# A graph network with two expert layers: first norms on another engine, four routing sets for three, the projection inside the experts' block, update weights on another queue

## The edit

In the first block ScalarE writes the normalised rows, one tile per instruction, with `X * rstd + (-mean * rstd)`; VectorE makes the statistics of the next group before that, and does the ranges of the edges after the third group's statistics. The clearing block behind it is gone; its semaphores are cleared later, by GpSimd in the second edge sum's block. The routing has four sets (9, 8, 4 and 4 tiles) for three (10, 10 and 5). The count of members in earlier tiles of a set, which VectorE added up tile by tile, comes from further matmuls with `ones` into the same bank; positions are found three tiles behind the set's last, not five. The bodies of `project` become functions called at the end of each engine's program in `update0`'s block, with one more wait on SyncE; `upper` stands in another buffer. In `update1` five loads of weights and biases are issued by ScalarE at the head of its program, and the first transposes stand ahead of the wait for `eW2`.

```diff
-                for g in range(NG):                              # VectorE, first block
-                    ...
-                    ln_stats(dve, st, tiles)
-                    dve.sem_inc(a_stats, 1)
-                    dve.wait_ge(a_std, g + 1)
-                    ln_apply(dve, st, tiles, HN[:, g * GRP:(g + 1) * GRP, :])
+                statistics(0)
+                for g in range(NG):
+                    shifts(g)                                    # reciprocal, -mean * rstd
+                    if g + 1 < NG:
+                        statistics(g + 1)
+                    if g == 1:
+                        ranges()
...
+                deviations(0)                                    # ScalarE, first block
+                for g in range(NG):
+                    act.wait_ge(a_shift, g + 1)
+                    for n in range(g * GRP, (g + 1) * GRP):
+                        if n == (g + 1) * GRP - 1 and g + 1 < NG:
+                            deviations(g + 1)
+                        nc.scalar.activation(HN[:, n, :], X[:, n, :], ACT.Identity, scale=r_b[:, n:n + 1], bias=r_a[:, n:n + 1]).then_inc(a_hn, 1)
...
-        end_phase()
...
-        SETS = [range(0, 10), range(10, 20), range(20, NT)]
+        SETS = [range(0, 9), range(9, 17), range(17, 21), range(21, NT)]
...
                 def rank(n, slot, use):                          # TensorE
                     for g, tiles in enumerate(SETS):
-                        if n == (min(tiles[-1] + 4, NT - 1)):
+                        if n == min(tiles[-1] + 2, NT - 1):
...
-                            nc.tensor.matmul(BANKS[7][:, 0:w], upto[:], OH1[:, tiles[0]:tiles[-1] + 1, :].rearrange("p t e -> p (t e)"), start=True, stop=False)
+                            nc.tensor.matmul(BANKS[7][:, 0:w], upto[:], members_of(b), start=True, stop=False)
+                            for t in range(1, len(tiles)):
+                                nc.tensor.matmul(BANKS[7][:, t * E:w], ones[:], members_of(b - t), start=False, stop=False)
                             nc.tensor.matmul(BANKS[7][:, 0:w], ones[:], CUM[:, 0:len(tiles), :].rearrange("p t e -> p (t e)"), start=False, stop=True).then_inc(c_rank, 1)
...
                             if g:                                # VectorE, members
                                 dve.wait_ge(c_rank, g)
-                                st(nc.vector.tensor_copy(before0[0], before0[len(SETS[g - 1])]))
+                            st(nc.vector.tensor_copy(CUM[:, 0:k, :], row(total0)))
                             st.wait()
-                            for t in range(1, k + 1):
-                                st(nc.vector.tensor_tensor(before0[t], before0[t - 1], OH1[:, a + t - 1, :], ALU.add))
+                            dve.sem_inc(c_mem, 1)
+                            if g + 1 < len(SETS):
+                                st(nc.vector.tensor_reduce(in_set, oh.rearrange("p t e -> p e t"), AX.X, ALU.add))
                                 st.wait()
-                            dve.sem_inc(c_mem, 1)
+                                st(nc.vector.tensor_tensor(total0, total0, in_set, ALU.add))
+                                st.wait()
...
-                        if n == min(tiles[-1] + 5, NT - 1):      # VectorE, positions
+                        if n == min(tiles[-1] + 3, NT - 1):
...
+                project_tensor(pe)                               # and so on each engine, behind experts0_...
+            sp.wait_ge(d_y, NS * E + 2 * NS + 1)                 # project_sync
...
-        with nc.Block() as block:
-            project(block)
...
-                clear(block, table_sems + f_sems + projected)
+                clear(block, table_sems + f_sems)
...
-                sp.dma_start(eW2s, io["L1_gnn_eW2"].rearrange("(c p) n -> p c n", p=P)).then_inc(u_w, 16)
-                rows_of(eb2s, "L1_gnn_eb2", u_w)
...
-                sp.dma_start(nW1s, io["L1_gnn_nW1"].rearrange("(c p) n -> p c n", p=P)).then_inc(v_w, 16)
-                sp.dma_start(nb1s, io["nb1_col"]).then_inc(v_w, 16)
...
-                sp.dma_start(nW2s, io["L1_gnn_nW2"].rearrange("(c p) n -> p c n", p=P)).then_inc(v_w, 16)
...
-                pe.wait_ge(u_w, 32)
                 turn_sums(0, 0)
+                pe.wait_ge(u_w, 32)
...
+                act.dma_start(eW2s, io["L1_gnn_eW2"].rearrange("(c p) n -> p c n", p=P)).then_inc(u_w, 16)
+                act.dma_start(eb2s, io["L1_gnn_eb2"].partition_broadcast(P)).then_inc(u_w, 16)
+                act.dma_start(nW1s, io["L1_gnn_nW1"].rearrange("(c p) n -> p c n", p=P)).then_inc(v_w, 16)
+                act.dma_start(nb1s, io["nb1_col"]).then_inc(v_w, 16)
+                act.dma_start(nW2s, io["L1_gnn_nW2"].rearrange("(c p) n -> p c n", p=P)).then_inc(v_w, 16)
```

More of the change, by code:

```diff
@@ L239, in build @@
         x_in = [phase_sem(f"x_in{g}") for g in range(NG)]
-        e_in, a_ready, a_stats, a_std, a_hn, a_st, a_const, a_mm = (
-            phase_sem(n) for n in ("e_in", "a_tail", "a_stats", "a_std", "a_hn", "a_st", "a_const", "a_dst_range"))
+        e_in, a_ready, a_stats, a_std, a_hn, a_st, a_const, a_mm, a_shift = (
+            phase_sem(n) for n in ("e_in", "a_tail", "a_stats", "a_std", "a_hn", "a_st", "a_const", "a_dst_range", "a_shift"))
         h0_out = phase_sem("h0_out")
@@ L258, in _ @@
                 sp.dma_start(gate_bs, io["L0_ffn_gate_b"].partition_broadcast(P)).then_inc(weights_in, 16)
[L259 to L262, removed]
+                for g in range(NG):
+                    sp.wait_ge(a_hn, GRP * (g + 1))
+                    sp.dma_start(H0.rearrange("(t p) d -> p t d", p=P)[:, g * GRP:(g + 1) * GRP, :],
+                                 HN[:, g * GRP:(g + 1) * GRP, :]).then_inc(h0_out, 16)
                 sp.wait_ge(h0_out, 16 * NG)
@@ L270, in _, with deviations @@
                 nc.scalar.preload_act_table(ACT.Sqrt)
-                with act.Fori(0, NG) as g:
-                    hold(act, a_stats, g + 1)
-                    nc.scalar.activation(std[:], mv[:, :, 1], ACT.Sqrt, bias=eps[:, 0:1]).then_inc(a_std, 1)
+                def deviations(g):
+                    act.wait_ge(a_stats, g + 1)
+                    nc.scalar.activation(r_c[:, g * GRP:(g + 1) * GRP], mv_h[:, g * GRP:(g + 1) * GRP, 1], ACT.Sqrt, bias=eps[:, 0:1]).then_inc(a_std, 1)
                 act.wait_ge(e_in, 16)
                 nc.scalar.activation(e_dst, dst_i, ACT.Copy)
-                act.wait_ge(e_conv, 32)
-                nc.scalar.activation(e_src, src_i, ACT.Copy)
+                deviations(0)
[5 more added lines that the diff above has]
+                        nc.scalar.activation(HN[:, n, :], X[:, n, :], ACT.Identity, scale=r_b[:, n:n + 1], bias=r_a[:, n:n + 1]).then_inc(a_hn, 1)
+                    if g == 0:
+                        act.wait_ge(e_conv, 32)
+                        nc.scalar.activation(e_src, src_i, ACT.Copy)
             @block.gpsimd
@@ L303, in _ @@
                 nc.vector.memset(ones_row[:], 1.0)
[L304 to L310, removed]
[L311 to L315 removed]
+                st = Steps(dve, a_st)
@@ L316, in _, with statistics, shifts @@
+                def statistics(g):
+                    tiles = range(g * GRP, (g + 1) * GRP)
+                    dve.wait_ge(x_in[g], 32 if g == NG - 1 else 16)
+                    for k, n in enumerate(tiles):
+                        st(nc.vector.bn_stats(stats[:, k, :], X[:, n, :]))
+                    st.wait()
+                    for k, n in enumerate(tiles):
+                        st(nc.vector.bn_aggr(mv_h[:, n, :], stats[:, k, :]))
                     st.wait()
                     dve.sem_inc(a_stats, 1)
+                def shifts(g):
+                    of = slice(g * GRP, (g + 1) * GRP)
@@ L318, in _, with ranges @@
                     dve.wait_ge(a_std, g + 1)
-                    ln_apply(dve, st, tiles, HN[:, g * GRP:(g + 1) * GRP, :])
+                    st(nc.vector.reciprocal(r_b[:, of], r_c[:, of]))
                     st.wait()
-                    dve.sem_inc(a_hn, 1)
+                    st(nc.vector.scalar_tensor_tensor(r_a[:, of], mv_h[:, of, 0], -1.0, r_b[:, of], ALU.mult, ALU.mult))
+                    st.wait()
+                    dve.sem_inc(a_shift, 1)
+                def ranges():
+                    dve.wait_ge(e_in, 16)
+                    nc.vector.tensor_reduce(lo_i[:], dst_i, AX.X, ALU.min).then_inc(a_mm, 1)
+                    nc.vector.tensor_reduce(hi_i[:], dst_i, AX.X, ALU.max).then_inc(a_mm, 1)
+                    nc.vector.tensor_scalar(mod_i, dst_i, P - 1, None, ALU.bitwise_and).then_inc(a_mm, 1)
+                    dve.wait_ge(a_mm, 3)
+                    nc.vector.tensor_copy(e_mod, mod_i)
+                    ranges_dve(dve)
@@ L323, in _ @@
+                statistics(0)
+                for g in range(NG):
+                    shifts(g)
[3 more added lines that the diff above has]
+                        ranges()
             @block.tensor
@@ L599, in build @@
```

(162 more changed lines are left out.)

121 lines of the change are left out of this document (removed).

## The program it belongs to

```python
edge_index = jnp.stack([src, dst])                       # 53125 edges, sorted by dst, 3125 nodes, D = 256
x = x + L0_gnn(layernorm(x), weight, src, dst, edge_weight)   # relu(segment_sum(w * (h @ W)[src], dst))
x = x + L0_ffn(layernorm(x), ...)    # top-1 of 8 experts, 256 -> 1024 -> 256, capacity 489
x = x + L1_gnn(layernorm(x), ...)    # m = relu([h[src], h[dst], attr] @ eW1 + eb1) @ eW2 + eb2
                                     # agg = segment_sum(m, dst); layernorm(h + MLP([h, agg]))
x = x + L1_ffn(layernorm(x), ...)    # top-2 of 8 experts, 256 -> 512 -> 256
# L0_ffn: pos = cumsum(one_hot(argmax logits)) decides which of an expert's rows a node takes
```

## Where the time went without the edit

| what | us |
|---|---|
| median of three runs | 2200.08 |
| the profiled execution, by its own timer | 2201.08 |
| its span in the trace | 2199.0 |

### Profiler output for the unedited kernel

How to read it: one execution, slowest core, us unless ns; L and a number is a source line. 1 busy time by engine, 2 the same in 40 slices (tenths; PEclk the granted TensorE clock), 3 DMA queues, 4 the chain that set the end, 5 groups by cost and what they waited for, 6 DMA issues and landing times. The chain is left out here.

```text
span 2199.0 us, 28035 instructions
## 1 busy us (share of the span) xinstructions
PE 1924.2 (88%) x5870; PEld 975.4 (44%) x5871; DVE 1091.5 (50%) x2354; ACT 674.8 (31%) x1151; POOL 1090.4 (50%) x1133
## 2 busy tenths in 40 slices
PE   1999999998875999699999999999969998399992
PEld 1433333333463666444333333333335556266662
DVE  6323323323350000186788888888854576334444
ACT  1433333333451222133333333333322211122220
POOL 2777777777412000153666666667621556512221
PEclk9655555555687999899999999999989999699996
DMA  4333333333434776188888888888866772222215
GB/s 147 103 100 103 101 102 102 101 102 101 158 106 155 268 265 248 49 286 302 253 243 246 243 247 243 245 243 246 243 176 172 174 148 64 44 62 67 62 59 189
DMA packets 185755, 360.82 MB, mean 164 GB/s; under 512 B 38603, under 2 KB 96287, under 8 KB 185303
## 3 DMA queue, kind: packets, MB, share of 16 engines
q0 software_dynamic: 63488, 188.31, 28.6%
q1 hardware_dynamic: 121848, 171.12, 25.4%
q10 hardware_dynamic: 351, 0.64, 0.1%
HBM read 257.00 MB, written 76.74 MB: 152 GB/s over the span
## 5 line engine op out<-in xcount | busy, mean ns | idle before, releaser
L528 PE MATMUL banks<-SCR 128*128 128x257 f32 x832 | 489.4, 698 | 46.0 <-ACT SCR L488 30.1
L1106 POOL DMA_INDIRECT SCR<-src_proj,src_items x416 | 399.3, 960 | 195.8 <-issue 87.8
L475 POOL DMA_INDIRECT SCR<-h_rows,src_items x416 | 409.7, 985 | 165.9 <-ACT SCR L488 74.6
L1193 PE MATMUL banks<-SCR 128*128 128x512 f32 x832 | 387.1, 608 | 3.9 <-DVE SCR L1154 3.9
L528 PEld LDWEIGHTS banks<-SCR 128*128 128x128 f32 x832 | 204.3, 304 | 330.6 <-ACT SCR L488 329.5
L1138 ACT ACTIVATE SCR<-SCR 128x1024 f32<-128x1024 f32 x208 | 219.9, 1057 | 360.9 <-DVE SCR L1167 360.9
L488 ACT ACTIVATE SCR<-SCR,w_items 128x256 f32<-128x256 f32 x416 | 211.2, 509 | 322.4 <-DMA SCR<-h_rows,src_items 320.6
L514 DVE TENSOR_TENSOR BIG<-BIG,banks 64x257 f32 x208 | 87.5, 421 | 356.7 <-PE banks L528 353.5
L1167 DVE TENSOR_TENSOR SCR<-SCR,banks 128x1024 f32<-128x1024 f32 x208 | 253.8, 1220 | 12.7 <-issue 4.0
L1193 PEld LDWEIGHTS banks<-SCR 128*128 128x128 f32 x832 | 150.4, 191 | 238.3 <-issue 157.9
L1204 PE MATMUL banks<-SCR,zeros 128*64 128x512 f32 x832 | 201.4, 605 | 0.0
(11 more groups left out here) (283 smaller groups left out, 2061.9 us busy)
## 6 DMA issues: line engine op xcount, KB each, us to landing
expert_in<-zeros SPq DMA_DIRECT2D x61, 512.0 KB, 11.2
BIG<-in_L_ffn_w SPq DMA_DIRECT2D x16, 1024.0 KB, 7.5
SCR<-in_attr_t SPq DMA_DIRECT2D x104, 128.0 KB, 3.6
SCR<-dst_proj SPq DMA_DIRECT2D x104, 128.0 KB, 4.5
BIG<-zeros SPq DMA_DIRECT2D x25, 512.0 KB, 4.0
XTRA<-BIG SPq DMA_DIRECT2D x92, 128.0 KB, 4.6
BIG<-in_L_ffn_W SPq DMA_DIRECT2D x16, 512.0 KB, 5.8
SCR<-expert_in SPq DMA_DIRECT2D x56, 128.0 KB, 2.0
```

Of the source, the lines that this page charges most:

```text
L475: nc.gpsimd.indirect_dma_start(out=rows0[:, n % R0, :], out_offset=None, in_=H0, in_offset=bass.IndirectOffsetOnAxis(ap=src_items[:, n:n + ...
L528: mm = nc.tensor.matmul(BANKS[slot][:, 0:257], S0[:, slot, t * P:(t + 1) * P], msg0[:, (slot * TPG + t) % NMSG, :], start=t == 0, stop=t = ...
L1106: nc.gpsimd.indirect_dma_start(out=f_rows[:, n % R1, :], out_offset=None, in_=PROJ, in_offset=bass.IndirectOffsetOnAxis(ap=src_items[:, n: ...
L1193: mm = nc.tensor.matmul(BANKS[t], f_cat[:, slot, t * P:(t + 1) * P], f_rhs[:, slot, :], start=True, stop=True)
```

## A guess before measuring

The prediction took the kernel as a row of stages split by barriers or full dependences, so earlier stage ends move everything behind. Savings of 7+10+5+3+1 = 26 us gave 2174 us, range 2163 to 2184.

## On the chip

Run time went down by 0.77%.

With the change the kernel takes 2183.78 us (median of four runs, 2180.93 to 2188.71) against 2201.22 us before in the same sitting: a ratio of 0.9923, 95% interval 0.9905 to 0.9941, so about 17 us less (13 to 21). The profiled execution took 2180.93 us, its span is 2179.2 us, 19.8 us less than before.

The account below looks back on a forecast made before the run.

Parts of the forecast that it names:

- First norms and the clearing block: First block: norms moved to ScalarE would give 5 us, the removed clearing block 2 us, together 7 us before the edge tables.
- the wait for rows of x: First block: VectorE's ranges were to move into this wait, part of the 5 us expected from the norms.
- Routing: Between tile loop and experts: four scatters instead of fifteen left behind the last positions, less added tile-loop work; 10 us saved.
- Projection in the experts' block: Between the experts' last store and first gather: the store's landing stays, the barrier goes, of 8.17 us waiting; 5 us saved.
- Fewer semaphore clears ahead of the update: Ahead of the update: about 27 fewer semaphore clears would save 1 us.
- Update weights on ScalarE's queue: Update's first hidden product, waiting 4.95 us for nW2: issue some 9 us earlier, on shared DMA engines, saves 3 us.
- The way named for a slower result: Experts: a quarter of their 240 us at half TensorE clock costs about 60 us, giving 2234 us; slower had chance 0.03.

## Afterwards

### Why the prediction was wrong in size, and where

The change made the kernel faster by about 17 us (ratio 0.9923, interval 0.9905 to 0.9941); 26 us were forecast, 2174 us for a measured 2183.78. The main cause of the gain is that four seams between stages became shorter, and that the stages behind them start sooner by as much and nearly keep their length: the two edge sums and the first experts took within 0.9 us of what they took before. In the pair of traces the seams gave 6.5 us ahead of the first edge sum, 8.2 in the routing, 3.1 between experts and projection and 1.6 ahead of the update, together 19.4 of 19.8 us.

- **First norms and the clearing block, 7 us forecast, 6.5 measured.** The size held. With the norms alone put back on VectorE, behind the ranges, the edge tables started 5.16 us later and the time was 2190.3 us (ratio 0.9955). One reading did not hold: the ranges were said to go into the wait for rows of x, but they stand between two rounds of statistics (16.24 to 22.18 us), and no wait for x is filled; the statistics could start at 7.14 us for 12.39, as the ranges had left their place.
- **Routing, 10 us forecast, 8.2 measured.** The mechanism was right: four scatters instead of fifteen are left behind the last positions, and the tail from the last logits to the first expert fell from 29.4 to 16.4 us. Mis-sized was the price of it in the tile loop: it grew by 4.8 us. The likely cause is 21 more small matmuls (42 rows of the trace, 7.4 us of TensorE's busy time) in an engine that was already busy 53 of 64 us; the fourth chain of VectorE steps was not tried apart from them. With the routing alone put back the first expert started 6.7 us later and the time was 2194.64 us (ratio 0.9972), the largest loss of any part.
- **Projection in the experts' block, 5 us forecast, 3.1 measured.** It was said that the last store's landing stays and the border goes. The landing did not stay: it went from 3.3 to 4.7 us, because the zeroing of the sums, which the border had kept behind it, now shares its DMA engines. Holding the zeroing back restored 3.3 us and gave the projection nothing, as the first gather, beside the zeroing, then took 4.3 us to land for 2.8. With the block alone put back the projection took 119.25 us instead of 115.97.
- **Fewer semaphore clears ahead of the update, 1 us forecast, 1.6 measured** (5.21 us before, 3.60 to 3.73 in all seven kernels with fewer). They were not put back alone.
- **Update weights on ScalarE's queue, 3 us forecast, 0.2 measured at the first hidden product, and no gain behind it shown.** This is the step that failed. It took the wait of 4.95 us for nW2 ahead of the first hidden product as a gate of the stage and expected 3 us of it back at the end; that the queues share the DMA engines was said, but priced too low.

  First, nW2 was issued 6.8 us sooner (9 were forecast; 17 transfers stood ahead of it before, not ten), but it took 14.0 us to land for 7.4. The weights and the edge sums' rows run on the same 16 DMA engines, busy 0.90 of that stretch before and 0.95 with the change; the rows now land later, and the first transposes went from 7.2 to 11.0 us from the block's start. The Trainium skill states the sharing, in "DMA: Bandwidth & Descriptors", section "Issuing engines are not separate DMA queues": transfers that ScalarE, SyncE and GpSimd start interleave on the same 16 engines, and starting them from several engines saves only issue time. The trace agrees: a transfer of 128 KB of those rows took 6.6 to 8.5 us by the medians, for 4.3 to 4.4 before.

  Second, the first hidden product is not the gate. With only 8 of the 128 partitions of the weights loaded it came 3.5 us sooner, but TensorE then waited 4.98 us for the rows of tile 4 and, at a granted clock of 0.50, the next products took 3.6 us for 1.9 before; the next group's first product gained 0.7 us, and the kernel took 2186.47 us. Before, with the change, with the weights back on SyncE and almost without them, the next group's first product came 28.9 to 29.6 us from the block's start; in four more kernels with the update of the change it came at 29.2 to 32.3. The wait for nW2 is the program's own besides: the first hidden product reads only nW1, but it waits for nW1, its bias and nW2 together.

The way named for a slower result, a fallen clock in the experts, did not come: they took 233.69 us for 233.46.

What stays open: by time alone only the routing is clear of the rest. With the norms, the projection or the weights put back the interval still overlaps the change's, and the four losses (6.5, 10.9, 8.3 and 4.7 us) add up to 30 us where the whole is 17, so they are no shares of it. The stages repeat better. In all profiles with the part in place the edge tables start at 36.4 to 37.3 us, the routing's stage takes 83.1 to 86.2 us and the projection 115.7 to 116.1; with the part put back they read 41.64, 91.56 and 119.25, within 1.5 us of before.

The weights are the open part. `update1`, from its first instruction to the second experts, took 294.3 us in the change's profile and 297.9 to 302.5 us in the five other profiles with the weights on ScalarE's queue, but 295.5 and 295.7 us in the two on SyncE's. The profiled run of the change was thus the shortest of its kind there, and it was the fastest of its four timed runs, which goes with a trace that shows 19.8 us where the median shows 17.4. So by the profiles the move may even have cost some 3 us; by the times, 2188.5 us with the weights put back on SyncE, it may have gained some. Neither is shown.

### What to carry to other kernels

A seam where the engines stand idle gave the end what was taken out of it here where the stage behind it started with the same work and nothing else moved into it; but a first gather that went out another 1.4 us sooner gave nothing, as it met the zeroing. So read the gap from the timeline, and look at what will run beside the earlier start. A wait on a transfer in a stretch where the DMA engines are nine tenths busy was not worth its length: another queue changed which transfer came late. Look for the next gate (here the rows of tile 4) before counting such a wait. Work moved off a chain onto an engine that is busy for five sixths of the loop must be priced in the loop.

### What the runs showed of the hardware

A wait of TensorE could cost twice. Eight rows of products of 128 x 256 took 1.89 us behind 1.47 us of idle time (granted clock 1.00), 3.36 us behind 2.86 us (0.60 on average over the transposes behind the wait and these products), and 3.62 us behind 4.98 us (0.50, the lower of the two levels): the engine lost the wait, and then time in the products. But not every wait did so: behind 2.18 us of idle time in the kernel before, eight rows of 128 x 512 took 3.67 us at a granted clock of 1.00. Nor did the cost grow evenly with the wait: behind 2.92 us the 128 x 256 products took 3.62 us in the kernel with the routing put back, and 3.07 us behind 3.21 us in the one with the projection in its own block.

In `update1` a group could be late by some 2 us with the same program. In the kernel with the projection in its own block, where the update is that of the change, TensorE waited for rows issued behind the second experts' weights; three more of the six profiles with the weights on ScalarE's queue have this wait (1.75 to 2.89 us), the change's own has not.

```profile
1703.92 1.06 PE L1600 MATMUL banks<-ident,XTRA 128*128 128x128 f32 x4 [2.02 <-DVE XTRA L1791]
```
